# Index counts applied by ScalarE after the turn, and the first group's low rope halves made by GpSimd, in a decoder block on eight cores

**Profile.** One profiled execution on the slowest core, in us unless ns is written; L12 is line 12 of the kernel. 1 busy time (PEld: TensorE's weight loads), 2 busy tenths in 40 slices (PEclk: granted clock), 3 DMA queues, 4 the chain that ended last, 5 costly groups with the idle time before them and its releaser, 6 DMA issues.

```text
span 222.7 us, 4558 instructions; the slowest of 8 cores (220.1 to 222.7 us)
## 1 busy us (share of the span) xinstructions
PE 185.1 (83%) x1646; PEld 158.5 (71%) x1646; DVE 172.7 (78%) x368; ACT 92.0 (41%) x190; POOL 104.4 (47%) x124
## 2 busy tenths in 40 slices
PE   0299795799899999999999999999998967744542
PEld 0187654676789989999978998989898856623221
DVE  4786957899898889989888847346987888679581
ACT  2004618304639277546525646026222533523230
POOL 3119685489969898787235350600104123150200
PEclk9999997999999999999999999999999999995555
...
GB/s 162 227 282 65 176 203 111 186 198 203 154 240 71 144 205 140 173 104 146 46 81 4 67 3 1 4 0 32 9 4 0 3 3 0 3 18 0 18 1 37
DMA packets 24168, 19.62 MB, mean 88 GB/s; under 512 B 16422, under 2 KB 20366, under 8 KB 24146
## 3 DMA queue, kind: packets, MB, share of 16 engines
...
HBM read 14.30 MB, written 4.51 MB: 84 GB/s over the span
## 4 chain that ended last, share of the span: by engine, by line
PE 71%; DVE 14%; DMA 4%; issue 3%; ACT 3%; POOL 2%; ACTq 0%; DVEq 0%; SPq 0%
PE slot L625 14%; PE slot L549 12%; PE slot L721 11%; PE slot L597 3%; PE slot L573 3%; PE slot L607 3%; PE slot L636 3%; DMA rotated_qk<-split 3%; PE slot L602 2%; PE slot L793 2%; PE slot L603 2%; PE slot L577 2%; DVE rope L1310 2%; DMA bqk<-in_bqk 2%; PE slot L809 2%
## 5 line engine op out<-in xcount | busy, mean ns | idle before, releaser
L721 PE MATMUL slot<-xT,wqk 128*128 128x200 f32 x160 | 36.1, 363 | 0.0
L721 PEld LDWEIGHTS slot<-xT,wqk 128*128 128x128 f32 x160 | 28.3, 207 | 2.6 <-issue 0.9
L625 PE MATMUL slot<-V,probs 101*100 101x68 f32 x256 | 25.0, 251 | 0.1
L625 PEld LDWEIGHTS slot<-V,probs 101*100 101x100 f32 x256 | 24.0, 168 | 0.5 <-issue 0.4
L1310 DVE TENSOR_TENSOR rope<-slot,rope_tables 128x800 f32<-128x800 f32 x20 | 19.6, 984 | 4.4 <-PE slot L721 3.7
L924 ACT ACTIVATE split<-rope_sums 128x400 f16<-128x400 f32 x20 | 10.8, 539 | 27.7 <-DMA rotated_qk<-split 15.6
L1035 POOL TENSOR_TENSOR ffn_rows<-ffn_rows 128x512 f32<-128x512 f32 (+2 forms) x8 | 11.2, 1406 | 23.3 <-DVE ffn_rows L1157 23.3
L938 ACT ACTIVATE probs<-slot 101x800 f32<-101x800 f32 x16 | 13.3, 836 | 11.7 <-PE slot L603 11.7
L549 PE MATMUL slot<-wo_hi,attn_outT_hi 128*100 128x256 f16 x64 | 17.4, 273 | 0.0
L549 PE MATMUL slot<-wo_hi,attn_outT_lo 128*100 128x256 f16 x64 | 17.4, 272 | 0.0
L549 PE MATMUL slot<-wo_lo,attn_outT_hi 128*100 128x256 f16 x64 | 17.4, 272 | 0.0
...
## 6 DMA issues: line engine op xcount, KB each, us to landing
...
```

What stands on the lines that cost most here:

```text
L625: ins = pe.matmul(tile(at, *t)[0:T, n // 4, (n % 4) * W:(n % 4) * W + W], PR[kind][0:keys, j % 2, n * T:(n + 1) * T], v, start=True, stop= ...
L721: ins = pe.matmul(out, wqk[:, u, c, col:col + P], xT[1][:, c, :], start=False, stop=(c == CD - 1))
```

**Timings so far.**

| | before |
|---|---|
| median of 3 runs | 224.77 us (223.6 to 231.29) |
| the profiled execution's own time | 224.46 us |
| its span on the slowest core | 222.7 us |
| TensorE busy | 185.1 us (83%) |
| VectorE busy | 172.7 us (78%) |
| GpSimd busy | 104.4 us (47%) |
| ScalarE busy | 92.0 us (41%) |
| chain that ended last | PE 71%, DVE 14%, DMA 4%, issue 3%, ACT 3%, POOL 2% |

**Task.**

```python
x = x + attn(layernorm(x))          # 32 heads, 8 key heads of 64, rope on q and k, a sink for each head
x = x + xattn(layernorm(x), ctx)    # 16 heads of 16, keys and values from ctx @ Wkv_expand.T
x = x + ffn(layernorm(x))           # D = 256, F = 704

def _qlinear(qx, scale_x, scale, W, idx, out_idx=None):
    Wr = W[:, idx]
    w_scale = max(abs(Wr), axis=1) / FP8_MAX
    qw = fp8(Wr / w_scale)
    y = qx * scale_x @ (qw * w_scale).T * scale
    return y if out_idx is None else y[:, out_idx]
```

**Patch.** TensorE adds, to each count unit, small matmuls that give the counts with channels on the partitions, and ScalarE keeps a quarter of them as one column per block ("quarter"). GpSimd's "round rows" is now the subtraction alone, written in float16, and ScalarE multiplies with the counts while it copies the turned rows out, one instruction per block of 128 channels. GpSimd makes the low halves of all ten quads of both groups; before it made those of group 1 and of quad 0. The lists of all five engines are laid in a new order; their heads are shown here for TensorE and GpSimd, the rest of the lists is left out.

```diff
-POOL_SPLITS = frozenset((1, n) for n in range(QUADS)) | {(0, 0)}
+POOL_SPLITS = frozenset((g, n) for g in range(NG) for n in range(QUADS))
...
     "pe": units("""
-        0.bias 0.xT.1 0.qk.0 0.qk.1 0.count.d 0.count.u 0.qk.2 0.qk.3 0.qk.4 0.qk.5 0.qk.6 0.v.0 0.v.1 0.qk.7 0.qk.8 0.ctxT
-        0.qk.9 1.xT.1 0.sink 1.qk.0 1.v.0 0.M.a.0.0 0.M.a.1.0 1.qk.1 1.qk.2 0.M.a.1.1 1.v.1 0.M.a.0.1 0.turn_rows.0
+        0.bias 0.xT.1 0.qk.0 0.qk.1 0.count.d 0.qk.2 0.count.u 0.qk.3 0.v.0 0.qk.4 0.qk.5 0.qk.6 0.v.1 0.qk.7 0.qk.8 0.qk.9
+        1.xT.1 0.sink 1.qk.0 1.v.0 0.M.a.1.0 0.M.a.0.0 1.qk.1 1.v.1 0.M.a.1.1 1.qk.2 0.M.a.0.1 1.qk.3 0.M.a.1.2 1.qk.4
...
     "pool": units("""
-        0.zero 0.ln.1 0.count.u 0.qk.0 0.qk.1 0.split.0 0.nrm.1 0.qk.2 0.qk.3 0.qk.4 0.mask_rows.0 0.qk.5 1.ln.1 0.qk.6
-        0.qk.7 0.qk.8 1.nrm.1 0.qk.9 1.qk.0 0.round_rows.0 1.split.0 1.qk.1 0.mask_rows.1 1.qk.2 1.split.1 1.split.2 1.qk.3
+        0.ln.1 0.zero 0.count.u 0.qk.0 0.qk.1 0.split.0 0.split.1 0.nrm.1 0.qk.2 0.qk.3 0.split.2 0.split.3 1.ln.1 0.qk.4
+        0.qk.5 0.split.4 0.mask_rows.0 0.qk.6 0.split.5 0.qk.7 0.split.6 1.nrm.1 0.qk.8 0.split.7 0.qk.9 0.split.8
+        0.split.9 1.qk.0 0.round_rows.0 1.split.0 1.qk.1 1.qk.2 0.mask_rows.1 1.split.1 1.split.2 1.qk.3 1.qk.4
...
@@ -280,9 +280,8 @@
         stage = [x[:].bitcast(F32)[:, 512 * k:512 * k + 512] for x in (XKs,) for k in range(STAGES)]
         wf = [FS[:, i * F:(i + 1) * F] for i in range(4)]
         wq = QTS
-        cnt4 = FB[:, 0:F]
         maskd = FB[:, F:2 * F]
-        cnt4u = FB[:, 2 * F:2 * F + D]
+        quarter = {w: sb(f"quarter_count_{w}", [P, n], F32) for w, n in (("d", FC), ("u", CD))}
         iota = wf[0]
         onehot_d = [FS[:, (2 + c) * F // 2:(3 + c) * F // 2].bitcast(BF16) for c in range(FC)]
         onehot_u = [FS[:, 4 * F + P * c:4 * F + P * (c + 1)].bitcast(BF16) for c in range(CD)]
@@ -319,7 +318,6 @@
         row_abs = sem("weight_row_abs")
         row_inv, row_k = sem("weight_row_inverse"), sem("weight_row_factor")
         row_sum = sem("weight_row_rounded")
-        row_sub = sem("weight_row_sub")
         row_q = sem("weight_row_quantised")
         row_sb = sem("weight_row_scale_spread")
         up_raw = sem("up_scales_raw")
@@ -679,6 +677,12 @@
                             k = FL if which == "d" and c == FC - 1 else P
                             ins = pe.matmul(tile(at, *unit)[:, h, 0:w], ones_b[0:k], onehot[c][0:k, h * w:(h + 1) * w],
                                             start=(c == 0), stop=(c == s - 1))
+                    for m in range(s):
+                        cc = FL if which == "d" and m == FC - 1 else P
+                        for c in range(s):
+                            k = FL if which == "d" and c == FC - 1 else P
+                            ins = pe.matmul(tile(at, *unit)[0:cc, 1, 512 - s + m:513 - s + m], onehot[c][0:k, m * P:m * P + cc],
+                                            ones_b[0:k, 0:1], start=(c == 0), stop=(c == s - 1))
                     ins.then_inc(full_sem(at, *unit), 1)
                 elif what == "turn rows":
 
@@ -829,9 +833,12 @@
                     act.activation(split_parts(n)[1], stage[stage_of(n)], ACT.Copy, scale=WS).then_inc(hi_done, 1)
                 elif what == "count":
 
-                    w, cnt = (F, cnt4) if unit[1] == "d" else (D, cnt4u)
+                    s = FC if unit[1] == "d" else CD
+                    full = s - 1 if unit[1] == "d" else s
                     act.wait_ge(count_rdy, 1 if unit[1] == "d" else 2)
-                    act.activation(cnt.rearrange("p (k n) -> p k n", k=2), ps[:, :, 0:w // 2], ACT.Copy,
+                    if full < s:
+                        act.activation(quarter[unit[1]][0:FL, full:s], ps[0:FL, 1, 511:512], ACT.Copy, scale=0.25)
+                    act.activation(quarter[unit[1]][:, 0:full], ps[:, 1, 512 - s:512 - s + full], ACT.Copy,
                                    scale=0.25).then_inc(free_sem(at, *unit), 1)
                 elif what == "masks":
 
@@ -854,7 +861,7 @@
                     mats, _c, rows, cols = wrows[n]
                     act.wait_ge(row_mask, n + 1)
                     if n >= 1:
-                        act.wait_ge(row_sub, n)
+                        act.wait_ge(row_q, n)
                     act.activation(wf[2][0:rows, 0:len(mats) * cols], wf[1][0:rows, 0:len(mats) * cols], ACT.Abs,
                                    scale=2.0 ** 20).then_inc(row_abs, 1)
                     act.wait_ge(row_max, n + 1)
@@ -873,14 +880,16 @@
                     ps = tile(at, *unit)
                     s = ps[:].bitcast(F16)
                     if mats == ("d",):
-                        act.activation(wdT[:, 0:FC - 1, c * P:(c + 1) * P],
-                                       s[:, 0, 0:(FC - 1) * P].rearrange("p (k n) -> p k n", n=P), ACT.Copy)
-                        act.activation(wdT[0:FL, FC - 1, c * P:(c + 1) * P], s[0:FL, 0, (FC - 1) * P:FC * P], ACT.Copy)
+                        for k in range(FC):
+                            p = slice(0, P if k < FC - 1 else FL)
+                            act.activation(wdT[p, k, c * P:(c + 1) * P], s[p, 0, k * P:(k + 1) * P], ACT.Copy,
+                                           scale=quarter["d"][p, k:k + 1])
                         ins = act.activation(sd_bc[:, c * P:(c + 1) * P], ps[:, 0, 512 - P:512], ACT.Copy, scale=2.0 / FP8_MAX)
                     else:
                         for m, wT in enumerate((wgT, wuT)):
-                            act.activation(wT[:, :, c * P:c * P + rows],
-                                           s[:, 0, m * D:(m + 1) * D].rearrange("p (k n) -> p k n", n=P)[:, :, 0:rows], ACT.Copy)
+                            for k in range(CD):
+                                act.activation(wT[:, k, c * P:c * P + rows], s[:, 0, m * D + k * P:m * D + k * P + rows], ACT.Copy,
+                                               scale=quarter["u"][:, k:k + 1])
                         for m, out in enumerate((sg_bc, su_bc)):
                             ins = act.activation(out[:, c * P:c * P + rows], ps[:, 0, D + P * m:D + P * m + rows], ACT.Copy,
                                                  scale=4.0 / FP8_MAX)
@@ -1031,15 +1040,10 @@
                     mats, _c, rows, cols = wrows[n]
                     m = len(mats)
                     pool.wait_ge(row_sum, n + 1)
-                    w = wf[3][0:rows, 0:m * cols]
-                    pool.tensor_tensor(w, w, wf[2][0:rows, 0:m * cols], ALU.subtract).then_inc(row_sub, 1)
-                    pool.wait_ge(row_sub, n + 1)
                     if n >= 1:
                         wait(pool, filled(at, "turn rows", n - 1))
-                    cnt = cnt4[0:rows, :] if mats == ("d",) else cnt4u[0:rows, :]
-                    pool.tensor_tensor(wq[0:rows, 0:m * cols].rearrange("p (m n) -> p m n", m=m),
-                                       w.rearrange("p (m n) -> p m n", m=m),
-                                       cnt.unsqueeze(1).broadcast_to([rows, m, cols]), ALU.mult).then_inc(row_q, 1)
+                    w = slice(0, m * cols)
+                    pool.tensor_tensor(wq[0:rows, w], wf[3][0:rows, w], wf[2][0:rows, w], ALU.subtract).then_inc(row_q, 1)
                 elif what == "mask up":
 
                     wait(pool, drained(at, "turn rows", FC - 1))
```

More of the change, by code:

```diff
@@ L64 @@
     "sp": units("""
[L65 to L69, removed]
@@ L70 @@
-        0.wload.22 0.wload.20 1.split.5 1.qload.0 1.split.6 1.qload.1 1.kload 1.split.7 1.qload.2 1.split.8 1.split.9
-        1.qload.3 0.xkload 0.mask_rows.6 1.mT.a.0.0 0.mT.c.0.0 1.mT.a.1.0 0.mask_rows.7 0.mT.c.1.0 1.xkload 1.mT.c.0.0
-        1.mT.c.1.0 0.D.0 0.D.1 1.D.0 1.D.1
+        0.load 0.wload.0 0.indices 0.consts.1 0.wload.1 0.wload.11 0.consts.2 0.wload.5 0.wload.2 0.wload.3 0.wload.10
+        1.load 0.wload.4 0.split.0 0.wload.6 0.split.1 0.later.0 0.wload.16 0.wload.8 0.split.2 0.wload.7 0.wload.9
@@ new lines @@
+        0.split.3 0.wload.13 0.split.4 0.kload 0.split.5 0.qload.0 0.split.6 0.split.7 0.qload.1 0.split.8 0.qload.2
+        0.split.9 0.later.1 1.split.0 0.qload.3 0.wload.14 0.sink 1.split.1 0.wload.12 0.mT.a.0.0 0.wload.17 0.wload.15
+        0.mT.a.1.0 1.split.2 1.split.3 0.wload.19 0.cload 0.wload.18 1.split.4 0.wload.21 0.wload.22 1.qload.0 0.wload.20
+        1.split.5 1.qload.1 1.split.6 1.split.7 1.kload 1.qload.2 1.split.8 1.split.9 1.cload 0.mask_rows.6 1.qload.3
+        0.xkload 1.mT.a.0.0 1.mT.a.1.0 0.mask_rows.7 0.mT.c.0.0 0.mT.c.1.0 1.xkload 1.mT.c.0.0 1.mT.c.1.0 0.D.0 0.D.1 1.D.0
@@ L73 @@
+        1.D.1
     """),
     "pe": units("""
-        0.bias 0.xT.1 0.qk.0 0.qk.1 0.count.d 0.count.u 0.qk.2 0.qk.3 0.qk.4 0.qk.5 0.qk.6 0.v.0 0.v.1 0.qk.7 0.qk.8 0.ctxT
-        0.qk.9 1.xT.1 0.sink 1.qk.0 1.v.0 0.M.a.0.0 0.M.a.1.0 1.qk.1 1.qk.2 0.M.a.1.1 1.v.1 0.M.a.0.1 0.turn_rows.0
-        0.M.a.0.2 1.qk.3 0.M.a.0.3 0.M.a.1.2 0.mT.a.0.0 1.qk.4 1.qk.5 0.M.a.1.3 0.S.a.0.0 0.S.a.0.1 0.turn_rows.1 0.V.a.0.0
```

(55 more changed lines are left out.)

11 lines of the change are left out of this document (added).

**After the run.** The kernel now needs 5.6% more time.

The kernel after takes 237.16 us (236.2 to 237.8, 4 runs). That is 1.0555 times the time of before, 95% interval [1.0476, 1.0633]: slower by 5.6%. The cores' spans, one profiled execution each, went from 220.1 to 222.7 us before to 228.8 to 235.9 us after, so the slowest core lost 13.2 us and the fastest 8.7 us. The cores' mean went from 221.6 to 232.6 us.

A forecast was written before the change was run, and what follows sets the result against it. The prediction took TensorE to bound the kernel from 60 us on. About 5 us of its earlier gaps closed, against 3.9 us filled by the count's matmuls, gave about 1 us less than 224.8: 223.8 us, range 220.5 to 227.5.

The forecast's parts named there:

- GpSimd ends about 2 us lighter, VectorE 7.3 us: Group 0's rope and weight rows: VectorE loses nine low halves (7.3 us); GpSimd gains 9.3 us, loses about 11 us.
- Less work elsewhere shortens the time only where it closes gaps before 60 us: TensorE bounds from 60 us; other engines' savings count only in its earlier 6.1 us of gaps, or in the tail.
- About 5 us of gaps closed: TensorE before 60 us: of 6.1 us of gaps, only partly VectorE's fault, about 5 us would close.
- GpSimd would then need 2.3 us a quad: Group 0's rope: with the low halves, GpSimd needs 1.28 + 1.03 = 2.3 us per quad.
- strongest rival: Group 0's rope: GpSimd and the stores pace it, no gaps close, 3.9 us come on top: 228.5 us.
- 3.9 us for 40 matmuls: TensorE, among the first projections: 40 one-column matmuls, each with a weight load, about 98 ns each, 3.9 us.
- ScalarE hides its 3 to 4 us: Turned rows: smaller pieces cost ScalarE about 3 to 4 us, hidden because it is 41% busy.

**Why the prediction was wrong.**

The prediction said 223.8 us, 220.5 to 227.5, and slower by over 2% one time in ten; measured were 237.16 us, 5.6% slower than 224.77.

**The main cause.** VectorE's subtractions that read two SBUF tensors, and some operations that read one, were held up by GpSimd's, at worst for a whole row of them. The low half of the weight wkv took 4.9 us instead of 0.67 on five of the eight cores, a low half of wo 3.3 instead of 0.68 on seven, the first normalisation 1.6 instead of 0.4 on all. Behind wkv's half TensorE stood for 2.3 us on the slowest core and then ran at half clock for 6.8 us; with GpSimd made to wait for that one operation, both were gone and the kernel took 233.06 us. With a second such wait, for the low half of wo, and the first one made somewhat longer, it took 230.14 us. The two waits thus brought back 7.0 of the 12.4 us lost, by adding idle time to GpSimd. Zeroing GpSimd's buffers ahead of the first norm, which takes the normalisation back to 0.4 us, brought nothing that the times show (230.6 us, one execution).

**The step that failed: "GpSimd ends about 2 us lighter, VectorE 7.3 us".** The sum took each engine's operations at their mean durations and let them be moved freely. GpSimd's part came true and more (104.4 to 99.7 us). VectorE's did not: 173.3 us busy, where before it was 172.7. Summed by instruction, its low halves of the rope (the splits) of 7.3 us left and its scaling and rounding of the weight rows took 3.3 us less, but wkv's half (+4.2), wo's halves (+2.4), the normalisations (+1.2) and the preparation of the sinks (+1.7) took 9.5 us more. Both parts of the change did this. With the low halves alone moved, the kernel took 229.8 and 230.3 us, about 5 us more than before, and an operation of the row work took 3.2 us instead of 0.5. With the counts alone moved, which gives GpSimd less to do, six cores span 226.5 to 230.8 us, in the mean 5.8 to 7.5 us more than before, and on one of them two of wo's halves took 3.0 and 3.5 us instead of 0.7. So it is not GpSimd's load that counts but which operations meet. The trace of before showed such meetings: VectorE's split had a mean of 810 ns, and one of 2.45 us on the slowest core beside a GpSimd that was busy throughout, where the shortest took 0.56. The prediction read the mean of that row and not its spread.

The Trainium skill, page "SBUF — State Buffer", section "Who interferes with whom", states that a VectorE instruction with two SBUF inputs contends with a GpSimd instruction that reads SBUF, and that the later one blocks until the first is through. The trace agrees on which operations suffer: the ones that read one operand from PSUM (a rope product, 984 ns before and 987 after) kept their time. On how long, it agrees on three cores, where wkv's half took 1.4 us and waited for one GpSimd instruction. On the other five it differs: the wait lasted a row of six, 4.1 us, where by the page it would have ended with the first, of 0.95 us. The measurement decides.

**"Less work elsewhere shortens the time only where it closes gaps before 60 us".** Right as far as it goes, and blind on one side: an engine off the chain can open gaps where there were none. On the slowest core TensorE came to be idle for 2.1, 1.6 and 2.4 us in the three stretches of 20 us from 60 to 120 us, which before had 0.0, 0.1 and 0.3 us.

**"About 5 us of gaps closed".** Mis-sized: TensorE's gaps from 20 to 60 us went from 6.1 to 4.2 us on the slowest cores, and 2 us of that was the count's own matmuls. The 6.1 us were also the gaps of one core, and near the largest: all eight had 2.9 to 6.2 us before and 3.6 to 4.4 us after. With the low halves alone moved, on the lists of before, the gaps widened to 9.9 us on the slowest core and the kernel was about 5 us slower. That GpSimd would then need 2.3 us a quad was in the prediction, and so was this outcome as its strongest rival, at 228.5 us (224.8 and 3.9 make 228.7), which lay outside its own range. What it left out was the larger part, the stalls later on.

**"3.9 us for 40 matmuls".** Too high. The 36 of the first count ran from 20.39 to 22.34 us, 54 ns each, less than the 96 ns that one weight load takes in the records; all 40 cost an estimated 2.2 us at that pace. This term does not explain the loss.

**"ScalarE hides its 3 to 4 us".** Right, with 4.3 us: 92.0 to 96.3 us, 41% busy as before, and all that TensorE waited for it at a turned block was 0.2 us, though six of its copies (1.6 us) lie on the chain that ended last.

Not shown: what makes up the last 5.4 us between the kernel with two waits and before. The estimated 2.2 us of the count's matmuls are in it, and TensorE's gaps from 60 to 80 us, 1.6 to 2.1 us even with the waits and the early zeroing, against 0.0 to 0.2 before; their cause is open. The newly laid lists are not a likely one for the whole: the new code on the lists of before ran at 231.3 to 236.0 us on the six cores that can be used, as slow as the kernel after.
